# The last batch tile of a recommender kernel contracted as two halves of 64 samples

## The edit

Only the last tile's way differs; the first fifteen tiles are gathered and summed as before. The last tile is contracted in two halves of 64 samples (`HB`). The first half's sums go through DRAM, with rows half as long. The second half's rotated sums come from 17 permutation matmuls whose matrices (`turns`, one more load at the start) are constants. TensorE, VectorE and ScalarE have new orders for the last tile; the network's layers also run once for each half.

```diff
+            def half_linear(x, lo, hi):
+                if lo == 0:
+                    pe.wait_ge(lin_ready, quarter(NT - 1, 2 * x + 1))
+                for i in range(lo, hi):
+                    d, f = divmod(i, FH)
+                    nc.tensor.matmul(ps_l1[:, d, x * HB:(x + 1) * HB], wz_sb[:, f, d * P:(d + 1) * P],
+                                     linT[:, 1, f, x * HB:(x + 1) * HB], start=(i == 0), stop=False)
...
+            def turn_second_half():
+
+                pe.wait_ge(s_ready, NT + 1)
+                pe.wait_ge(gram_lo_moved, quarter(NT - 1, 2))
+                pe.wait_ge(gram_hi_moved, quarter(NT - 1, 2))
+                pe.wait_ge(turns_loaded, DMA_INC)
+                for c in range(NR):
+                    m = P if c < NR - 1 else E
+                    dst = ps_s[0:m, 0:HB] if c == NR - 1 else \
+                        ps_g[:, 0, c // 2, (c % 2) * HB:(c % 2 + 1) * HB]
+                    mm = nc.tensor.matmul(dst, turns_sb[:, c, 0:m], s_now[0:E, HB:TB], start=True, stop=True)
+                mm.then_inc(turned, 1)
...
-            step(NT - 1, 1, NT // 2)
-            t, parity = NT - 1, 1
-            double_sums(t)
-            contract_linear(t, parity, 0, LIN)
-            contract_inner(t, parity, 0, INN)
-            contract_outer(t, 0, OUT)
-            layer1(t)
-            layer2(t)
-            layer3(t)
+            t, use = NT - 1, NT // 2
+            double_sums(t - 1)
+            contract_linear(t - 1, 0, 0, LIN)
+            contract_inner(t - 1, 0, 0, INN1)
+            transposes(t, 1, use, 0)
+            contract_inner(t - 1, 0, INN1, INN)
+            grams(t, 0)
+            contract_outer(t - 1, 0, OUT1)
+            transposes(t, 1, use, 1)
+            contract_outer(t - 1, OUT1, OUT)
+            grams(t, 1)
+            layer1(t - 1)
+            half_linear(0, 0, LIN)
+            transposes(t, 1, use, 2)
+            layer2(t - 1)
+            half_inner(0, 0, INN)
+            grams(t, 2)
+            layer3(t - 1)
+            double_first_half()
+            transposes(t, 1, use, 3)
+            half_outer(0)
+            grams(t, 3)
+            turn_second_half()
+            half_layer1(0)
+            half_linear(1, 0, LIN)
+            half_layer2(0)
+            half_inner(1, 0, INN)
+            half_layer3(0)
+            half_outer(1)
+            half_layer1(1)
+            half_layer2(1)
+            half_layer3(1)
...
+            t = NT - 1
+            quarter_in(t, 0)
+            form_pairs(t - 1)
+            quarter_gram(t, 1, 0)
+            quarter_in(t, 1)
+            spread_half(0)
+            quarter_gram(t, 1, 1)
+            bias_l1(t - 1)
+            quarter_in(t, 2)
+            pairs_first_half()
+            quarter_gram(t, 1, 2)
+            quarter_in(t, 3)
+            spread_half(1)
+            bias_half(0)
+            quarter_gram(t, 1, 3)
+            pairs_second_half()
+            bias_half(1)
```

More of the change, by code:

```diff
@@ L17, in build_rec @@
 def build_rec(nc, sparse_t, dense_t, tables, wz_t, wpi_t, wpo_a, wpo_b, w1, w2, w3,
-              bias_cols, b3, ident, stack2, field_base, out):
+              bias_cols, b3, ident, stack2, turns, field_base, out):
     F, V, E = tables.shape
@@ L33, in build_rec @@
     NR = E // 4 + 1
+    HB = TB // 2
     DH = D1 // P
@@ L67, in build_rec @@
         stack_sb = sb("stack_sb", [E, P])
+        turns_sb = sb("turns_sb", [E, NR, P])
         raw = sb("raw", [P, NT * CALLS], I32)
@@ L77, in build_rec @@
         s_half = sb("s_half", [P, NQ, SQ])
-        s_now = sb("s_now", [E, TB])
+        s_now = sb("s_now", [P, TB])
         s_rot = sb("s_rot", [P, NR, TB])
@@ L101, in build_rec @@
         mlp_loaded = sem("mlp_loaded")
+        turns_loaded = sem("turns_loaded")
         bias_loaded = sem("bias_loaded")
@@ L120, in build_rec @@
         rot_loaded = sem("rot_loaded")
+        s_copied = sem("s_copied")
+        turned = sem("turned")
         pairs_ready = sem("pairs_ready")
@@ L155, in _, with bounce_sums @@
             sp.dma_start(b3_sb[:], b3.rearrange("(a n) -> a n", a=1)).then_inc(mlp_loaded, DMA_INC)
-            with sp.Fori(0, NT) as t:
+            sp.dma_start(turns_sb[:], turns).then_inc(turns_loaded, DMA_INC)
+            def bounce_sums(t, n):
                 sp.wait_ge(s_ready, t + 1)
                 for h in range(2):
-                    sp.dma_start(s_dram[h * E:(h + 1) * E, :], s_now[:]).then_inc(s_stored, DMA_INC)
+                    sp.dma_start(s_dram[h * E:(h + 1) * E, 0:n], s_now[0:E, 0:n]).then_inc(s_stored, DMA_INC)
                 sp.wait_ge(s_stored, (t + 1) * (2 * DMA_INC))
@@ L165, in _ @@
                     src = bass.AP(tensor=s_dram.tensor, offset=h * TB,
-                                  ap=[[TB, E], [2 * TB, chunks], [1, TB]])
-                    sp.dma_start(s_rot[h * E:(h + 1) * E, 0:chunks, :], src).then_inc(rot_loaded, DMA_INC)
-            sp.wait_ge(y_ready, 1 + NT)
+                                  ap=[[TB, E], [2 * TB, chunks], [1, n]])
+                    sp.dma_start(s_rot[h * E:(h + 1) * E, 0:chunks, 0:n], src).then_inc(rot_loaded, DMA_INC)
+            with sp.Fori(0, NT - 1) as t:
+                bounce_sums(t, TB)
+            bounce_sums(NT - 1, HB)
+            sp.wait_ge(y_ready, 2 + NT)
             sp.dma_start(out.rearrange("(a n) -> a n", a=1), y_sb[:]).then_inc(out_stored, DMA_INC)
@@ L219, in double_sums @@
                 pe.wait_ge(s_ready, t + 1)
-                nc.tensor.matmul(ps_s[:, 0:TB], stack_sb[:], s_now[:],
+                nc.tensor.matmul(ps_s[:, 0:TB], stack_sb[:], s_now[0:E, :],
                                  start=True, stop=True).then_inc(s_doubled, 1)
@@ L297, in step, with half_inner @@
                 layer3(t - 1)
+            def half_linear(x, lo, hi):
[5 more added lines that the diff above has]
+                                     linT[:, 1, f, x * HB:(x + 1) * HB], start=(i == 0), stop=False)
+            def half_inner(x, lo, hi):
+                if lo == 0:
+                    pe.wait_ge(gram_lo_moved, quarter(NT - 1, 2 * x + 1))
+                    pe.wait_ge(gram_hi_moved, quarter(NT - 1, 2 * x + 1))
+                for i in range(lo, hi):
+                    d, j = divmod(i, JW)
+                    nc.tensor.matmul(ps_l1[:, d, x * HB:(x + 1) * HB], wpi_sb[:, j, d * P:(d + 1) * P],
+                                     gram[:, 1, j, x * HB:(x + 1) * HB], start=False, stop=False)
@@ new lines, in half_outer, with half_layer1 @@
+            def half_outer(x):
+                pe.wait_ge(pairs_ready, NT + x)
+                for i in range(DH * NR):
+                    d, c = divmod(i, NR)
+                    k = P if c < NR - 1 else E
+                    mm = nc.tensor.matmul(ps_l1[:, d, x * HB:(x + 1) * HB], wpo_sb[0:k, c, d * P:(d + 1) * P],
+                                          pairs[0:k, c, x * HB:(x + 1) * HB], start=False, stop=(i == DH * NR - 1))
+                mm.then_inc(l1_done, 1)
+            def half_layer1(x):
+                pe.wait_ge(y_ready, NT + x)
+                c0 = (NT - 1) * TB + x * HB
+                for m in range(DH):
+                    dst = ps_mlp[:, m, x * HB:(x + 1) * HB]
+                    nc.tensor.matmul(dst, w1_dense[:, m * P:(m + 1) * P], dense_sb[:, c0:c0 + HB],
+                                     start=True, stop=False)
+                    if m == 0:
+                        pe.wait_ge(l1_ready, NT + x)
+                    for k in range(DH):
+                        mm = nc.tensor.matmul(dst, w1_sb[:, k, m * P:(m + 1) * P], l1[:, k, x * HB:(x + 1) * HB],
+                                              start=False, stop=(k == DH - 1))
+                mm.then_inc(layer1_done, 1)
@@ new lines, in half_layer2, with half_layer3 @@
+            def half_layer2(x):
+                pe.wait_ge(h1_ready, NT + x)
+                for k in range(DH):
+                    mm = nc.tensor.matmul(ps_h2[:, x * HB:(x + 1) * HB], w2_sb[:, k, :],
+                                          h1[:, k, x * HB:(x + 1) * HB], start=(k == 0), stop=(k == DH - 1))
+                mm.then_inc(layer2_done, 1)
+            def half_layer3(x):
+                pe.wait_ge(h2_ready, NT + x)
+                nc.tensor.matmul(ps_y[:, x * HB:(x + 1) * HB], w3_sb[:], h2[:, x * HB:(x + 1) * HB],
+                                 start=True, stop=True).then_inc(layer3_done, 1)
@@ new lines, in double_first_half @@
+            def double_first_half():
+                pe.wait_ge(s_ready, NT)
+                nc.tensor.matmul(ps_s[:, 0:HB], stack_sb[:], s_now[0:E, 0:HB],
+                                 start=True, stop=True).then_inc(s_doubled, 1)
+            def turn_second_half():
[9 more added lines that the diff above has]
+                mm.then_inc(turned, 1)
@@ L372, in spread_sums @@
                 dve.wait_ge(sum_ready, quarter(t, NQ - 1))
-                dst = s_now[:].rearrange("p (j h s) -> p h j s", h=2, s=SQ)
```

(73 more changed lines are left out.)

## What the kernel has to compute

```python
emb = tables[jnp.arange(F)[None, :], sparse]              # (2048, 32, 64)
Lz = jnp.einsum('bfe,dfe->bd', emb, Wz) + bz              # linear, d = 256
inner = jnp.einsum('bie,bje->bij', emb, emb)
Lp_inner = jnp.einsum('bij,dij->bd', inner, Wpi) + bpi
s = emb.sum(axis=1)
outer = s[:, :, None] * s[:, None, :]
Lp_outer = jnp.einsum('bij,dij->bd', outer, Wpo) + bpo
L1 = Lz + Lp_inner + Lp_outer + B1
h = jnp.tanh(jnp.concatenate([L1, dense], axis=1) @ W1 + b1)
h = jnp.tanh(h @ W2 + b2)
out = (h @ W3 + b3)[:, 0]
```

## Where the time went without the edit

| what | before |
|---|---|
| time, median of 3 runs | 681.14 us (678.55 to 681.37) |
| the profiled execution: time, span | 680.72 us, 678.9 us |
| TensorE busy, share of the span | 538.8 us, 79% |
| GpSimd busy, share of the span | 483.9 us, 71% |
| ScalarE, VectorE busy | 326.9 us, 285.0 us |
| chain that ended last | GpSimd 71%, issue 23%, TensorE 4%, rest 2% |
| last gather landed | 644.75 us after the span's start |
| last matmul of the last contraction ended | 670.74 us |

### Profiler output for the unedited kernel

How to read it: one execution, slowest core, us unless ns; L and a number is a source line. 1 busy time by engine, 2 the same in 40 slices (tenths; PEclk the granted TensorE clock), 3 DMA queues, 4 the chain that set the end, 5 groups by cost and what they waited for, 6 DMA issues and landing times.

```text
span 678.9 us, 11273 instructions
## 1 busy us (share of the span) xinstructions
PE 538.8 (79%) x4224; PEld 490.0 (72%) x4224; DVE 285.0 (42%) x754; ACT 326.9 (48%) x842; POOL 483.9 (71%) x516
## 2 busy tenths in 40 slices
PE   0328989797898888788697889888897887887897
PEld 0218878686887778678596878777796786777786
DVE  1355525354343535343354444335443443543430
ACT  0465636554454555444456355445634454553530
POOL 5777777777777777777777777777777777777600
PEclk9999969697887989888897888879889796978978
DMA  8614151321414123141412314141141414114130
GB/s 309 237 28 94 28 94 28 70 51 29 91 27 94 26 61 59 27 93 27 94 25 47 74 27 94 26 95 25 32 89 26 95 25 92 28 31 93 26 69 0
DMA packets 55396, 43.88 MB, mean 65 GB/s; under 512 B 9971, under 2 KB 46659, under 8 KB 54851
## 3 DMA queue, kind: packets, MB, share of 16 engines
q1 hardware_dynamic: 38852, 26.87, 17.1%
q0 software_dynamic: 16384, 16.81, 11.9%
q10 hardware_dynamic: 144, 0.00, 0.0%
HBM read 42.59 MB, written 1.06 MB: 64 GB/s over the span
## 4 chain that ended last, share of the span: by engine, by line
POOL 71%; issue 23%; PE 4%; DMA 1%; ACT 1%; DVE 0%; POOLq 0%; DVEq 0%
POOL emb L184 71%; PE ps_l L228 1%; PE ps_l L246 1%; PE ps_l L237 1%; ACT linT L452 0%; DMA emb<-tables,rows_all 0%; DMA raw<-sparse_t 0%; PE ps_mlp L258 0%; PE ps_mlp L265 0%; POOLq L38 0%; PE ps_mlp L271 0%; PE ps_mlp L255 0%; ACT h L467 0%; PE ps_s L220 0%; DVE embT L361 0%
## 5 line engine op out<-in xcount | busy, mean ns | idle before, releaser
L184 POOL DMA_INDIRECT emb<-tables,rows_all x512 | 483.7, 945 | 159.2 <-issue 155.7
L452 ACT COPY linT<-embT 64x256 f32<-64x256 f32 x256 | 162.7, 635 | 276.7 <-DVE embT L361 274.4
L361 DVE COPY embT<-ps_t 128x512 f32<-128x512 f32 x64 | 44.3, 692 | 272.5 <-PE ps_t L199 272.4
L327 ACT COPY gram<-ps_g 32x64 f32<-32x64 f32 x512 | 136.4, 266 | 39.9 <-PE ps_g L211 33.5
L327 DVE COPY gram<-ps_g 32x64 f32<-32x64 f32 x512 | 135.4, 264 | 38.1 <-PE ps_g L211 31.7
L246 PE MATMUL ps_l<-pairs,wpo_sb 128*128 128x128 f32 (+1 forms) x1088 | 147.7, 294 | 0.0
L228 PE MATMUL ps_l<-linT,wz_sb 128*128 128x128 f32 x1024 | 146.9, 312 | 0.1
L228 PEld LDWEIGHTS ps_l<-linT,wz_sb 128*128 128x128 f32 x1024 | 142.8, 227 | 3.3 <-issue 2.5
L246 PEld LDWEIGHTS ps_l<-pairs,wpo_sb 128*128 128x128 f32 (+1 forms) x1088 | 138.3, 205 | 7.6
L199 PE MATMUL ps_t<-id_sb,emb 128*128 128x128 f32 x256 | 49.3, 324 | 100.7 <-DMA emb<-tables,rows_all 100.6
L199 PEld LDWEIGHTS ps_t<-id_sb,emb 128*128 128x128 f32 x256 | 32.7, 161 | 109.5 <-DMA emb<-tables,rows_all 67.9
(11 more groups left out here) (27 smaller groups left out, 108.4 us busy)
## 6 DMA issues: line engine op xcount, KB each, us to landing
s_rot<-s_scratch SPq DMA_DIRECT2D x16, 544.0 KB
emb<-tables,rows_all POOLq DMA_INDIRECT x512, 2.4
s_rot<-s_scratch SPq DMA_DIRECT2D x16, 512.0 KB
wpo_sb<-wpo_a SPq DMA_DIRECT2D x1, 2176.0 KB, 16.3
wpo_mirror<-wpo_b SPq DMA_DIRECT2D x1, 2176.0 KB, 21.7
wz_sb<-wz_t SPq DMA_DIRECT2D x1, 2048.0 KB, 8.6
wpi_sb<-wpi_t SPq DMA_DIRECT2D x1, 1024.0 KB, 10.7
s_scratch<-s_now SPq DMA_DIRECT2D x32, 32.0 KB
```

Of the source, the lines that this page charges most:

```text
L184: nc.gpsimd.indirect_dma_start(out=emb[:, t % 2, c, :], out_offset=None, in_=rows, in_offset=bass.IndirectOffsetOnAxis(ap=rows_all[:, n:n ...
L327: last = copy(dst, src)
L361: nc.vector.tensor_copy(embT[:, j, :], ps_t[:]).then_inc(embT_ready, 1)
L452: last = nc.scalar.copy(linT[g * E:(g + 1) * E, parity, :, c0:c0 + SQ], src)
```

## On the chip

The kernel now needs 7.1% more time.

The changed kernel takes 728.67 us (median of 4 runs, 727.24 to 729.1) where the kernel before takes 680.70 us beside it: ratio 1.0707, 95% interval 1.0678 to 1.0736. It is 48.0 us slower.

The account below looks back on a forecast made before the run. GpSimd's gather issuing was taken to bound the kernel until the last gather, then TensorE alone. Stepping through the order gave output at 675.5 us, 1.6 earlier; with some lost to the clock, 680.0 us was predicted, range 673.5 to 688.0.

Parts of the forecast that it names:

- The pace of a 64-column record: Last tile's contraction: a 64-column record takes 72 ns at full clock, so two halves cost 23.6 us for some 19.5.
- The clock: Granted clock of 0.50 after the new 3 us wait probably takes back some of the 1.6 us gain.
- a gain of 1.6 us: End of the kernel: stepping through the new order puts the last output at 675.5 us, 1.6 us earlier.
- The way to the slower side: Halves' records: weight load limits each to about 100 ns, time about 690 us; slower by over 0.5% had chance 0.30.
- The waits: TensorE idles about 3 us before layer1 of the tile before, and outer matmuls wait about 2 us for pairs.
- TensorE and not the gathers would be the limit: Kernel's end: few gaps waiting for gathers remain, so TensorE becomes the limit from about 620 us on.
- The turns: Second half's rotated sums: 17 permutation matmuls add 2.4 us on TensorE.
- The times along the way: Last tile: last transposes about 649 us, first outer half ends 654, turns 657.5, second half 671, output 675.5.
- the layers behind it: After the second half: shorter network layers take about 4.7 us for 6.4.

## Afterwards

### Why the prediction was wrong

The main cause: a float32 matmul record that streams 64 columns behind a load of 128 weight columns takes as long as one that streams 128 (121 and 124 ns at full clock). Cutting the last tile in halves doubles the number of its contraction's records. Besides, where a long stream of such records began at 1.2 GHz, TensorE stayed there: from the first record to the last in the halves alone, and through both linear halves of the changed kernel. The contraction of the last tile went from 20.2 to 61.5 us, 41.3 of the 48.0 us. When only the last tile's contraction of the kernel before was cut into halves, the time rose from 680.9 to 734.6 us; with only the new order it rose to 683.9.

- **The pace of a 64-column record** was estimated at 72 ns, between 60 (columns set it) and 120 (the weight load sets it). It measured 121 ns at full clock. This is the step that failed: two halves were to cost 23.6 us for 19.5, and took 61.5 (42.1 where the clock came back). Streaming each half's columns twice left a record at 124 ns; loading half of the weight columns brought it to 68 and the kernel to 688.8 us. The Trainium skill, "TensorE: Matmul & The Clock Gate", section "LDWEIGHTS (loading the stationary operand)", says that a load's time goes with the columns of the weights alone and not with their rows. By its formula 128 columns take 107 ns and 64 take 53, an estimate from the page. At full clock the outer records agree in kind and lie about 14 ns higher (121 and 68 ns); the 17 permutation matmuls (turns), with 64 rows and 128 weight columns, took 3.52/32 = 110 ns.
- **The clock** was to take back part of a gain of 1.6 us behind a new wait of 3 us. It fell behind that wait as said, but then stayed at 0.50 through the whole first linear half (13.55 us). It fell again at 680 us, with no wait ahead of it, and stayed at 0.50 to the end. Such records don't always go with the low clock: the first outer half began at 1.00 and ran its 8.11 us there. What started the second fall is open. It came behind the permutation matmuls and a layer, with each half's columns streamed twice as well. That the clock could stay low under a busy TensorE was not in the sum; this is the second step that failed. With the columns streamed twice and nothing else changed, it came back within both linear halves: the contraction took 42.1 us instead of 61.5 and the kernel 706.1 instead of 728.7. So 19.4 us of the contraction's growth hang on the clock; the other 21.9 us (42.1 less 20.2) are the pace, with a short stretch of low clock in them.
- **The way to the slower side** had the right mechanism, a pace set by the load, but sized it at 100 ns a record where 121 were measured, and left the clock out: 690 us.
- **The waits** held: TensorE waited 2.95 us for the bias ahead of the layer of the tile before (3 expected) and 1.91 us for the pairs (2 expected). That TensorE and not the gathers would be the limit held too. The new order with the tile contracted whole cost 3.0 us.
- **The turns** were put at 2.4 us and took 3.8, by the same mis-sized pace.
- **The times along the way** slipped with the pace: the last transposes ran at 664.8 us (649 expected), the second half ended at 718.6 us (671 expected), and the layers behind it took 6.2 us at the low clock (4.7 expected).

Contraction (41.3 us) and turns (3.8) leave 2.9 us for the rest: new waits and the layers at the low clock, less the gaps that were filled. They were not measured apart. Where only half of the weight columns were loaded, only half of the outputs were formed; that fewer outputs, rather than the shorter load, made its records shorter wasn't tried apart.

### What to carry to other kernels

Before a matmul's streamed side is cut, look at the weight loads beside the matmuls. Here the 68 outer loads of the kernel before were busy for 8.25 us beside 8.34 us of matmuls; half the columns saved nothing, and the cut doubled the loads. Price a tail by the number of weight loads in it, at the clock that the stretch really gets. A busy TensorE in a trace is no sign of a full clock; read the granted clock of each stretch.

### What the runs showed of the hardware that was not expected

With the halves alone, TensorE ran records of 64 columns behind 128 weight columns for 71.5 us without a gap, and the granted clock stayed at 0.50 from the first to the last. The Trainium skill, "TensorE: Matmul & The Clock Gate", section "What's actually happening", ties the higher level to a TensorE that has been busy. Busy by the trace's records was not enough here, so the measurement decides. In the changed kernel's order the clock also stayed at 0.50 through the linear halves. There, with 128 columns behind the same loads, or with 64 columns behind 64 weight columns, it came back to 1.00.

Streaming twice the columns through the same matmuls made the kernel 22.6 us faster (706.1 us against 728.7).
